# Local transformer: mixes and scores in two halves, the next layer's tables scaled one per tile, other orders of calls

## The chip, the cores and the metric

The program runs on all 8 cores of one Trainium2 chip. Its time is the device time of the slowest core, in microseconds. A core has TensorE (PE, with its weight loads PEld), VectorE (DVE), ScalarE (ACT), GpSimd (POOL), SyncE (SP, which here issues the DMAs) and a shared memory SBUF beside PSUM, into which PE writes.

## What is computed

Four pairs of an attention and a feed-forward part, each with a residual sum and a layer norm. The change touches the last part, a local transformer of DEPTH = 6 layers on the tokens of one sequence. Cut to what matters:

```python
for i in range(6):
    x = attn_layer(shift_tokens(x), Wqkv[i], q_scale[i], k_scale[i], Wo[i]) + x
    x = ffn_layer(shift_tokens(x), ln_g[i], ln_b[i], W1[i], b1[i], W2[i], b2[i]) + x

def attn_layer(x, Wqkv, qs, ksc, Wo):          # 16 heads of 64, windows of 32
    q, k, v = split(x @ Wqkv)
    q = l2norm(q) * qs;  k = l2norm(k) * ksc
    q = q * cos * scale + rotate_half(q) * sin * scale
    k = k * cos / scale + rotate_half(k) * sin / scale
    return local_attention(q, k, v) @ Wo       # softmax over own and previous window

def ffn_layer(x, g, b, W1, b1, W2, b2):
    a, gate = split((normalise(x) * g + b) @ W1 + b1)
    return a * gelu(gate) @ W2 + b2
```

The last kernel multiplies `cos * scale`, `sin * scale` and the two for the keys with the layer's `q_scale` and `k_scale` once a layer: these four products are the rotary tables (`ly.table`, 128 x 5 x 64 each).

## The kernel before, in words

Each core holds 5 tiles of 128 tokens (LT = 5), so the local transformer has 30 steps: step = 5 x layer + tile. `local_transformer` (from line 2429) writes for each engine a list of calls by hand: a prologue and then `body(step)`, in which the calls belong to different steps. In the body of step s the engines project and rotate step s + 2, turn and scale the keys and queries of s + 1 and take its scores, take the probabilities and the mix of step s, and do the feed-forward part of s - 1 and s - 2. Nothing but the order of these calls, and semaphores between engines, sets the order of the work. No planner is involved.

PE (body from line 2741): `project(step, n)` for n = 0 to 5 (line 2623: 128 x 512 each; n = 0, 1 keys, 2, 3 queries, 4, 5 values), `turn_probs`, `turn_keys`, `turn_queries` (transposes, line 2630), `mix` (probabilities by values, 128 small matmuls, line 2681), `ffn_out` (2721), `scores` (128 small matmuls on a mask, lines 2653 and 2659), `shifted` (turns x, 2610), `turn_mixed`, `ffn_turn` (2703), `out_project` (2697), `ffn_hidden` (2713). The bank in which a product of `turn` or of the feed-forward part is laid is one of two (`p_x`), each filled in a fixed order, and a fill waits until ACT or DVE has emptied the one before. `scores` waits for the queries' copies by ACT, for POOL's `keys_before` (s_kp) and for the emptied score banks; `ffn_hidden` writes into the same banks and waits for DVE's `diff` of the next step (s_sub).

DVE (body from 2911): `centre` (maximum and difference of the scores, 2833 and 2837, for two halves), `scale_keys` (the tile `kn`, 2825: both operands in SBUF), `shares` (sum of the probabilities, 2841, and its reciprocal), `result` (2858), `edge`, four `rotate` (two products each from PSUM and a table, 2803 and 2805), `ffn_product`, `ffn_moments`, two `norms` (sums of squares, 2812, and a floor), `normalise` (2853), `ffn_result` (2893), `ffn_normalise` (2877).

ACT (body from 3044) squares the projections (2964), copies turned tiles out of PSUM (2949), takes the exponentials (2981), the affine part `xn` (3016) and the gates (3023). Its list isn't changed.

POOL (body from 3151): `reciprocal_norms` (a power on 128 x 16, line 3100, 2.9 us), `scale_queries` (`qn`, 3107, both operands in SBUF), four `add` (3092), `ffn_bias`, `ffn_roots` (3134), `keys_before` (3119), and at tile 0 `scale_tables` (3086), which waits for the DMA of the next layer's scales (issued by SP in `next_layer`) and makes the four tables one behind the other. The four adds count on one semaphore, s_add, and the tables on another, s_table.

Of the kernel before, what the change touches and what calls it, by code (L numbers as in the profile page):

```python
# [10 lines left out]
ALU = mybir.AluOpType  # L11
# [3 lines left out]
P = 128  # L15
# [6 lines left out]
LT = 5  # L22
# [2406 lines left out]
def local_transformer(nc, g):  # L2429
# [4 lines left out]
    with Phase(nc, "loc") as ph:  # L2434
# [89 lines left out]
        with nc.Block() as block:  # L2524
# [75 lines left out]
            def _(pe):  # L2600
# [39 lines left out]

                def scores(step):
                    s = step % 2
                    for b in range(2):
                        pe.wait_ge(s_clean[b], filled(b, "QT", step))
                    pe.wait_ge(s_kp, step + 1)
                    if step > 0:
                        pe.wait_ge(s_sub, step * 2)
                    if step > 2:

                        pe.wait_ge(s_h, step - 2)  # L2650
                    later = min(tile(step), 1)
                    for half in range(2):
                        pe.matmul(p_s[half][:].rearrange("p (a k) -> p a k", k=SPAN), ident16[:],
                                  mask16[:, later:later + 1, :].to_broadcast([P, PAIRS, SPAN]), start=True, stop=False)
                    for pair in range(PAIRS):
                        for w in range(WINDOWS):
                            for half in range(2):
                                at = slice(half * LOCAL_DH, (half + 1) * LOCAL_DH)
                                mm = pe.matmul(p_s[half][w * WINDOW:(w + 1) * WINDOW, pair * SPAN:(pair + 1) * SPAN],
                                               qT[at, pair, w * WINDOW:(w + 1) * WINDOW],  # L2660
                                               kT[at, s, pair, w * WINDOW:w * WINDOW + SPAN], start=False, stop=(pair == PAIRS - 1))
                    mm.then_inc(s_s, 1)

# [3 lines left out]

                def mix(step):
                    s = step % 2
                    for b in range(2):  # L2670
                        pe.wait_ge(s_clean[b], filled(b, "PT", step))
                    pe.wait_ge(s_own[s], (step // 2 + 1) * OWN)
                    if step > 0:
                        pe.wait_ge(s_cross[1 - s], (step + 1) // 2 * CROSS)
                        pe.wait_ge(s_norm, step * 2)
                    pe.sem_inc(s_go, 1)
                    for pair in range(PAIRS):
                        for w in range(WINDOWS):
                            for half in range(2):
                                at = slice(half * SPAN, (half + 1) * SPAN)  # L2680
                                mm = pe.matmul(p_o[half][w * WINDOW:(w + 1) * WINDOW, pair * LOCAL_DH:(pair + 1) * LOCAL_DH],  # L2681
                                               pT[at, pair, w * WINDOW:(w + 1) * WINDOW],
                                               vw[at, s, w, pair * LOCAL_DH:(pair + 1) * LOCAL_DH], start=True, stop=True)
                    mm.then_inc(s_pv, 1)

# [38 lines left out]
                def prologue():  # L2724
# [10 lines left out]
                    pe.wait_ge(s_ready, 2)  # L2735
                    scores(0)
                    project(1, 4)
# [3 lines left out]
                def body(step):  # L2741
# [12 lines left out]
                    if there(step):  # L2754
                        mix(step)
                    if there(step - 2):
                        ffn_out(step - 2)
                    if there(step + 2):
                        project(step + 2, 3)
                    if there(step + 1):  # L2760
                        scores(step + 1)
                    if there(step + 3):
                        shifted(step + 3)
                    if there(step):
                        turn_mixed(step)
                    if there(step + 2):
                        project(step + 2, 4)
                    if there(step - 1):
                        ffn_turn(step - 1)
                    if there(step + 2):  # L2770
                        project(step + 2, 5)
                    if there(step):
# [7 lines left out]
            def _(dve):  # L2780
# [11 lines left out]
                def rotate(step, n):  # L2792
                    if tile(step) == 0 and n == 0:
                        dve.wait_ge(s_table, 4 * layer(step) + 4)
                    dve.wait_ge(s_sq, step * 4 + (n + 1))
# [115 lines left out]
                def body(step):  # L2911
                    if there(step):
                        centre(step)
                    if there(step + 1):
                        scale_keys(step + 1)
                    if there(step):
                        shares(step)
                    if there(step - 1):
                        result(step - 1)
                    if there(step + 3):  # L2920
                        edge(step + 3)
# [4 lines left out]
                    if there(step + 2):  # L2926
                        rotate(step + 2, 1)
                    if there(step - 1):
                        ffn_moments(step - 1)
                    if there(step + 2):  # L2930
                        rotate(step + 2, 2)
                        norms(step + 2, 0)
                    if there(step):
# [145 lines left out]
            def _(pool):  # L3079
                def scale_tables(n):  # L3080
                    pool.wait_ge(s_scales, 16 * n + 16)
                    if n > 1:

                        pool.wait_ge(s_mul, (n - 1) * LT * 4)
                    for i in range(4):
                        pool.tensor_tensor(ly.table[:, n % 2, i], rotary[:, i], ly.scales[:, n % 2, i:i + 1, :].to_broadcast([P, LT, LOCAL_DH]),
                                           ALU.mult).then_inc(s_table, 1)

# [47 lines left out]
                def prologue():  # L3136
                    pool.memset(zero[:], 0.0).then_inc(s_zero, 1)
                    pool.memset(vw[:, 0, 0, :], 0.0).then_inc(s_clear, 1)
                    pool.wait_ge(s_const, 32)
                    scale_tables(0)  # L3140
                    keys_before(0)
# [9 lines left out]
                def body(step):  # L3151
                    if there(step + 1):
                        reciprocal_norms(step + 1, 1)
                        scale_queries(step + 1)
                    if there(step + 2):
                        add(step + 2, 0)
                    if there(step - 1):
                        ffn_bias(step - 1)
                    if there(step + 2):
                        add(step + 2, 1)  # L3160
                    if there(step - 1):
                        ffn_roots(step - 1)
                    if there(step + 1):
                        keys_before(step + 1)
                    if there(step + 2):
                        add(step + 2, 2)
                        add(step + 2, 3)
                        reciprocal_norms(step + 2, 0)
                    if there(step) and tile(step) == 0 and layer(step) + 1 < DEPTH:
                        scale_tables(layer(step) + 1)  # L3170

# [210 lines left out]
```

## Time and profile before

| | |
|---|---|
| time, median of 3 runs | 1409.05 us (1407.57 to 1413.51) |
| the profiled execution | 1417.13 us |
| its span, the slowest core (core 6) | 1415.3 us |
| spans of the eight cores | 1389.8 to 1415.3 us |
| busy share of the span: PE, DVE, ACT, POOL | 84%, 69%, 55%, 36% |
| mean granted TensorE clock of core 6, of the others | 0.916; 0.919 to 0.925 |
| the local transformer on core 6 | about 772 to 1403 us |

A row of the timeline has the start in us from the span's start, the duration in us, the engine, the line of the kernel, the operation, the tile written and those read, their shapes, how many instructions are merged in the row, and in brackets how long the engine stood idle before it and whom it waited for. Ends of matmuls are modelled. The shares of the table are means over stages with different limits, so they say nothing about the stage in question; its own rows do.

### The profile page before, as it was taken

The page shows a single profiled execution, that of the slowest core. Times are in us where ns is not written, and L with a number is a line of the kernel's source. Part 1 is how long each engine was busy: PE and PEld are TensorE (multiplying, and loading weights), DVE is VectorE, ACT ScalarE, POOL GpSimd, SP SyncE. Part 2 cuts the span into 40 slices and gives each one's busy share as a digit, 9 for nine tenths or more (in the row PEclk, how much of TensorE's full clock was granted, in tenths as well). Part 3 has the DMA queues.
Part 4 walks back from the last instruction along what each step waited for, and adds up shares of the span by engine and source line. Part 5 has one row for each costly group of instructions (what it writes and reads, how often), then busy time and mean ns, then how long its engine had stood idle before and what let it go on. Part 6 is the DMA issues. An engine that isn't in the chain of part 4 may idle for free. (4 is left out here: it accounts for less than half of the span.)

```text
span 1415.3 us, 39130 instructions; the slowest of 8 cores (1389.8 to 1415.3 us)
## 1 busy us (share of the span) xinstructions
PE 1186.7 (84%) x15647; PEld 820.0 (58%) x15647; DVE 973.3 (69%) x2047; ACT 783.0 (55%) x1297; POOL 502.5 (36%) x420
## 2 busy tenths in 40 slices
PE   5999999994849998788575779989888899898984
PEld 3566666663526775566343456666666666566663
DVE  2788888884357425666344778888888778778862
ACT  2788888883313433355322456666756666566662
POOL 0000000002100003100104877777777767776740
PEclk7899999997768999799676899999999999999996
DMA  5400000001300000000200224333333333333220
GB/s 165 114 19 20 20 20 19 20 12 33 103 3 1 1 0 1 1 3 3 87 17 1 56 70 101 78 87 97 88 95 81 91 79 88 84 86 78 65 66 14
DMA packets 70805, 73.17 MB, mean 52 GB/s; under 512 B 25867, under 2 KB 44577, under 8 KB 70370
## 3 DMA queue, kind: packets, MB, share of 16 engines
q1 hardware_dynamic: 70626, 70.68, 19.4%
q8 instruction: 125, 2.05, 0.6%
q14 instruction: 54, 0.44, 0.1%
HBM read 34.39 MB, written 2.95 MB: 26 GB/s over the span
## 5 line engine op out<-in xcount | busy, mean ns | idle before, releaser
L3092 POOL TENSOR_TENSOR loc_rot<-loc_rot,loc_part 128x512 f32<-128x512 f32 x120 | 153.7, 1282 | 140.7 <-DVE loc_part L2805 140.7
L2623 PE MATMUL loc_p_w<-local_wqkv,loc_sT 128*128 128x512 f32 x360 | 195.6, 628 | 3.7 <-DVE loc_part L2805 2.2
L634 DVE CUSTOM_DVE_ANT_0 att_biased<-att_p_s,time_bias 128x1024 f32<-128x1024 f32 x128 | 156.3, 1222 | 43.5 <-ACT att_probs L684 28.3
L3100 POOL TENSOR_TENSOR loc_rnorm<-loc_floor,minus_half 128x16 f32<-128x16 f32 x60 | 173.6, 2906 | 0.2
L684 ACT ACTIVATE att_probs<-att_biased,att_least 128x1024 f32<-128x1024 f32 x128 | 147.5, 1152 | 46.6 <-DVE att_least L634 42.6
L575 PE MATMUL att_p_t<-ident,att_probs 128*128 128x128 f32 x1024 | 142.6, 277 | 6.8 <-DVE att_pT L642 5.4
L2803 DVE TENSOR_TENSOR loc_rot<-loc_p_w,local_table 128x512 f32<-128x512 f32 x120 | 82.6, 689 | 92.0 <-ACT loc_square L2964 78.4
L575 PEld LDWEIGHTS att_p_t<-ident,att_probs 128*128 128x128 f32 x1024 | 118.3, 142 | 43.2 <-issue 15.8
L2964 ACT ACTIVATE loc_square<-loc_p_w 128x512 f32<-128x512 f32 x120 | 69.3, 606 | 93.9 <-PE loc_p_w L2623 93.9
L721 POOL COPY att_v<-v_all 128x64 f32<-128x64 f32 x16 | 3.8, 238 | 272.0 <-PE att_p_o L587 272.0
L642 DVE COPY att_pT<-att_p_t 128x512 f32<-128x512 f32 x128 | 87.8, 686 | 3.0 <-PE att_p_t L575 3.0
L566 PE MATMUL att_p_s<-k_pair,q_pair 72*128 72x512 bf16 x256 | 81.9, 403 | 6.0 <-PEq L390 5.5
L707 ACT ACTIVATE att_pT<-att_p_t 128x512 f32<-128x512 f32 x128 | 75.4, 589 | 14.3 <-PE att_p_t L575 10.6
L2805 DVE TENSOR_TENSOR loc_part<-loc_p_w,local_table 128x512 f32<-128x512 f32 x120 | 81.5, 680 | 0.0
L2812 DVE TENSOR_REDUCE loc_power<-loc_square 128x8 f32<-128x512 f32 x120 | 76.0, 674 | 0.0
L2697 PEld LDWEIGHTS loc_p_x<-local_wo,loc_oT 128*128 128x128 f32 x480 | 59.8, 196 | 14.5 <-issue 14.5
L587 PE MATMUL att_p_o<-att_pT,att_v 128*32 128x512 f32 x512 | 68.0, 604 | 0.0
L2623 PEld LDWEIGHTS loc_p_w<-local_wqkv,loc_sT 128*128 128x128 f32 x360 | 58.9, 204 | 14.2 <-DVE loc_part L2805 6.8
L566 PEld LDWEIGHTS att_p_s<-k_pair,q_pair 72*128 72x128 bf16 x256 | 30.3, 160 | 58.7 <-DVE att_least L634 38.6
L2681 PE MATMUL loc_p_o<-loc_vw,loc_pT 64*32 64x64 f32 x3840 | 51.7, 230 | 11.4 <-issue 10.5
L1282 PE MATMUL route_p_hid<-xT,expert_w 128*128 128x512 f32 x128 | 61.0, 621 | 0.0
L1299 PEld LDWEIGHTS route_p_out<-expert_w,route_hidden 128*128 128x128 f32 x496 | 57.4, 192 | 4.8 <-issue 4.8
(426 smaller groups left out, 2548.2 us busy)
## 6 DMA issues: line engine op xcount, KB each, us to landing
loc_vw<-loc_v SPq DMA_DIRECT2D x478, 64.0 KB, 2.0
local_wqkv<-in_L_ffn_Wqkv SPq DMA_DIRECT2D x36, 256.0 KB, 3.9
local_wo<-in_L_ffn_Wo SPq DMA_DIRECT2D x6, 512.0 KB, 4.2
q_pair<-q_terms SPq DMA_DIRECT2D x48, 48.0 KB
k_pair<-k_terms SPq DMA_DIRECT2D x48, 48.0 KB
local_w<-in_L_ffn_W1p SPq DMA_DIRECT2D x6, 384.0 KB, 3.3
prj_xT<-in_L_attn_xT SPq DMA_DIRECT2D x2, 1024.0 KB, 9.4
expert_w<-in_L_ffn_w SPq DMA_DIRECT2D x1, 2048.0 KB, 10.7
```

Of the source, the lines that this page charges most:

```text
L566: mm = pe.matmul(p_s[t % 2][:, n * CH:(n + 1) * CH], queries, at(k, n * CH, CH), start=True, stop=True)
L575: mm = pe.transpose(p_t[n][:, j * P:(j + 1) * P], probs[:, t % 2, kt * P:(kt + 1) * P], g.ident[:])
L634: dve.tensor_tensor_reduce(biased[:, t % 2, :], p_s[t % 2][:], g.time_bias[:, TB - 1 - t:TB - 1 - t + SEQ], 1.0, -NEG, ALU.add, ALU.min, l ...
L642: dve.tensor_copy(pT[:, t // MIXED_TILES, HALF:KT, t % MIXED_TILES * P:(t % MIXED_TILES + 1) * P], p_t[1][:].rearrange("p (k q) -> p k q", ...
L684: act.activation(probs[:, t % 2, :], biased[:, t % 2, :], ACT.Exp, bias=least[:, t % 2:t % 2 + 1], scale=-1.0)\
L707: act.activation(pT[:, t // MIXED_TILES, 0:HALF, t % MIXED_TILES * P:(t % MIXED_TILES + 1) * P], p_t[0][:].rearrange("p (k q) -> p k q", q ...
L2623: pe.matmul(p_w[n % 2][:], sT[:, step % 2, 0:P], ly.wqkv[:, side(step), m * CH:(m + 1) * CH], start=True, stop=True)\
L2803: dve.tensor_tensor(rot[:, m], of, cos.to_broadcast([P, HH, LOCAL_DH]), ALU.mult)
L2805: dve.tensor_tensor(part[:, m].rearrange("p h (a d) -> p h a d", a=2), swapped, sin.rearrange("p b (a d) -> p b a d", a=2).to_broadcast([P ...
L2812: dve.tensor_reduce(power[:, m * HH:(m + 1) * HH], square[:, m], AX.X, ALU.add).then_inc(s_red, 1)
L3092: pool.tensor_tensor(rot[:, m], rot[:, m], part[:, m], ALU.add).then_inc(s_add, 1)
L3100: pool.tensor_tensor(rnorm[:, half], floor_[:, half], g.minus_half[:, 0:LOCAL_HEADS], ALU.pow).then_inc(s_pow, 1)
```

## The change

In words: `mix` and `scores` of PE get a parameter `part` and do four pairs of heads each; `ffn_out` of step s - 2 stands between the two halves of `mix`. The halves of `scores` stand side by side. Behind the scores, project 4 goes ahead of `turn_mixed` and project 5 ahead of `ffn_turn`. DVE does `shares` and `result` ahead of `scale_keys`, and the first `norms` ahead of `ffn_moments` and the third `rotate`. POOL scales one table in the body of each tile 0 to 3, the keys' two first; the rotation with n = 0 of a new layer waits for two tables and that with n = 2 for four. POOL's second `add` goes behind the fourth, and `ffn_roots` directly behind `ffn_bias`. ACT's and SP's lists stay as they are.

```diff
-                def scores(step):
+                def scores(step, part):
                     s = step % 2
-                    for b in range(2):
-                        pe.wait_ge(s_clean[b], filled(b, "QT", step))
-                    pe.wait_ge(s_kp, step + 1)
...
+                    pe.wait_ge(s_clean[part], filled(part, "QT", step))
+                    if part == 0:
+                        pe.wait_ge(s_kp, step + 1)
...
-                    for pair in range(PAIRS):
+                    for pair in range(4 * part, 4 * part + 4):
...
-                def mix(step):
+                def mix(step, part):
...
                     if there(step):
-                        mix(step)
+                        mix(step, 0)
                     if there(step - 2):
                         ffn_out(step - 2)
+                    if there(step):
+                        mix(step, 1)
                     if there(step + 2):
                         project(step + 2, 3)
                     if there(step + 1):
-                        scores(step + 1)
+                        scores(step + 1, 0)
+                        scores(step + 1, 1)
                     if there(step + 3):
                         shifted(step + 3)
+                    if there(step + 2):
+                        project(step + 2, 4)
                     if there(step):
                         turn_mixed(step)
                     if there(step + 2):
-                        project(step + 2, 4)
+                        project(step + 2, 5)
                     if there(step - 1):
                         ffn_turn(step - 1)
-                    if there(step + 2):
-                        project(step + 2, 5)
                     if there(step):
                         out_project(step)
...
-                    if tile(step) == 0 and n == 0:
-                        dve.wait_ge(s_table, 4 * layer(step) + 4)
+                    if tile(step) == 0 and n % 2 == 0:
+                        dve.wait_ge(s_table, 4 * layer(step) + 2 + n)
...
                         centre(step)
-                    if there(step + 1):
-                        scale_keys(step + 1)
-                    if there(step):
                         shares(step)
                     if there(step - 1):
                         result(step - 1)
+                    if there(step + 1):
+                        scale_keys(step + 1)
...
                         rotate(step + 2, 1)
+                        norms(step + 2, 0)
                     if there(step - 1):
                         ffn_moments(step - 1)
                     if there(step + 2):
                         rotate(step + 2, 2)
-                        norms(step + 2, 0)
...
-                def scale_tables(n):
+                def scale_table(n, i):
...
-                    for i in range(4):
-                        pool.tensor_tensor(ly.table[:, n % 2, i], rotary[:, i], ly.scales[:, n % 2, i:i + 1, :].to_broadcast([P, LT, LOCAL_DH]),
-                                           ALU.mult).then_inc(s_table, 1)
+                    i = (i + 2) % 4
+                    pool.tensor_tensor(ly.table[:, n % 2, i], rotary[:, i], ly.scales[:, n % 2, i:i + 1, :].to_broadcast([P, LT, LOCAL_DH]),
+                                       ALU.mult).then_inc(s_table, 1)
...
                         scale_queries(step + 1)
+                    if there(step) and tile(step) in (1, 2, 3) and layer(step) + 1 < DEPTH:
+                        scale_table(layer(step) + 1, tile(step))
                     if there(step + 2):
                         add(step + 2, 0)
                     if there(step - 1):
                         ffn_bias(step - 1)
-                    if there(step + 2):
-                        add(step + 2, 1)
-                    if there(step - 1):
                         ffn_roots(step - 1)
                     if there(step + 1):
                         keys_before(step + 1)
                     if there(step + 2):
                         add(step + 2, 2)
                         add(step + 2, 3)
+                        add(step + 2, 1)
                         reciprocal_norms(step + 2, 0)
                     if there(step) and tile(step) == 0 and layer(step) + 1 < DEPTH:
-                        scale_tables(layer(step) + 1)
+                        scale_table(layer(step) + 1, 0)
```

## Rows read from the trace of the kernel before

**Rows 1.** Timeline of core 6, DVE, starts of one instruction of each step
```profile
1000.30 1.21 DVE L2841 TENSOR_REDUCE loc_total<-loc_probs 128x16 f32<-128x1024 f32 x1
1019.42 1.21 DVE L2841 TENSOR_REDUCE loc_total<-loc_probs 128x16 f32<-128x1024 f32 x1
1041.25 1.21 DVE L2841 TENSOR_REDUCE loc_total<-loc_probs 128x16 f32<-128x1024 f32 x1
1060.89 1.21 DVE L2841 TENSOR_REDUCE loc_total<-loc_probs 128x16 f32<-128x1024 f32 x1
```

**Rows 2.** Timeline of core 6, the members of a plain step's loop
```profile
1000.24 1.60 PE L2713 MATMUL loc_p_s<-loc_xn,local_w 128*128 128x128 f32 x12 [0.69 <-ACT loc_xn L3016]
...
1005.97 1.09 ACT L2964 ACTIVATE loc_square<-loc_p_w 128x512 f32<-128x512 f32 x2
...
1006.61 0.69 DVE L2803 TENSOR_TENSOR loc_rot<-loc_p_w,local_table 128x512 f32<-128x512 f32 x1 [1.15 <-ACT loc_square L2964]
...
1017.60 0.69 DVE L2837 TENSOR_TENSOR loc_diff<-loc_p_s,loc_top 128x512 f32<-128x512 f32 x1
...
1018.32 0.63 ACT L2981 ACTIVATE loc_probs<-loc_diff 128x512 f32<-128x512 f32 x1 [0.61 <-DVE loc_diff L2837]
...
1022.50 0.69 DVE L2803 TENSOR_TENSOR loc_rot<-loc_p_w,local_table 128x512 f32<-128x512 f32 x1 [1.26 <-ACT loc_square L2964]
```

**Rows 3.** The same plain step, the instructions that the change moves
```profile
1006.98 1.76 PE L2681 MATMUL loc_p_o<-loc_vw,loc_pT 64*32 64x64 f32 x128
...
1009.20 0.57 POOL L3134 TENSOR_TENSOR loc_f_rstd<-loc_f_var,minus_half 128x1 f32<-128x1 f32 x1
...
1009.71 0.40 POOL L3119 COPY loc_kT<-loc_kT 128x256 f32<-128x256 f32 x1
...
1011.29 1.28 DVE L2853 TENSOR_TENSOR loc_o<-loc_p_o,loc_share 128x512 f32<-128x512 f32 x2
...
1014.04 1.27 POOL L3092 TENSOR_TENSOR loc_rot<-loc_rot,loc_part 128x512 f32<-128x512 f32 x1 [2.70 <-DVE loc_part L2805]
...
1015.27 2.92 POOL L3100 TENSOR_TENSOR loc_rnorm<-loc_floor,minus_half 128x16 f32<-128x16 f32 x1
...
1016.72 1.95 PE L2697 MATMUL loc_p_x<-local_wo,loc_oT 128*128 128x128 f32 x16
```

**Rows 4.** The step behind it, in which POOL scales the tables
```profile
1020.16 3.33 POOL L3086 TENSOR_TENSOR local_table<-local_rotary,local_scales 128x320 f32<-128x320 f32 x4 [1.97 <-DMA local_scales<-in_L_ffn_scales]
...
1023.45 2.89 POOL L3100 TENSOR_TENSOR loc_rnorm<-loc_floor,minus_half 128x16 f32<-128x16 f32 x1
...
1026.42 1.90 POOL L3107 TENSOR_TENSOR loc_qn<-loc_rot,loc_rnorm 128x1024 f32<-128x1024 f32 x1
...
1028.38 1.97 PE L2630 MATMUL loc_p_x<-ident,loc_qn 128*128 128x128 f32 x8 [3.09 <-POOL loc_qn L3107]
```

**Rows 5.** Busy time by stretch: us, PE, PEld, DVE, ACT, POOL, granted clock, DMA, GB/s
```profile
1000.30:1019.40 19.10, 17.53 (x339) 12.59 (x339) 16.41 (x34) 12.99 (x25) 12.79 (x10) 1.00 0.31 74
1019.40:1041.25 21.85, 17.73 (x333) 12.71 (x334) 16.53 (x35) 12.99 (x25) 18.44 (x15) 0.92 0.35 96
...
1283.60:1305.10 21.50, 19.18 (x339) 13.72 (x339) 16.55 (x35) 12.96 (x25) 13.96 (x11) 0.92 0.30 73
```

**Rows 6.** DVE and POOL side by side; last two: duration ns min/median/max, first and last start
```profile
999.03 2.90 POOL L3100 TENSOR_TENSOR loc_rnorm<-loc_floor,minus_half 128x16 f32<-128x16 f32 x1
999.16 1.23 DVE L2825 TENSOR_TENSOR loc_kn<-loc_rot,loc_rnorm 128x1024 f32<-128x1024 f32 x1
...
821.07 4.31 POOL L3086 TENSOR_TENSOR local_table<-local_rotary,local_scales 128x320 f32<-128x320 f32 x4
821.19 1.82 DVE L2825 TENSOR_TENSOR loc_kn<-loc_rot,loc_rnorm 128x1024 f32<-128x1024 f32 x1 [0.27 <-POOL loc_rnorm L3100]
...
L3092 POOL TENSOR_TENSOR loc_rot<-loc_rot,loc_part x120: 1263/1272/2342, 777.9 to 1357.0; 128x512 f32<-128x512 f32 x120
...
L3107 POOL TENSOR_TENSOR loc_qn<-loc_rot,loc_rnorm x30: 1900/1902/2782, 790.3 to 1364.1; 128x1024 f32<-128x1024 f32 x30
```

More of the change, by code:

```diff
@@ L2639, in turn_queries @@
                     turn("QT", step, lambda pair: qn[:, 2 * pair:2 * pair + 2, :].rearrange("p h d -> p (h d)"))
-                def scores(step):
+                def scores(step, part):
                     s = step % 2
-                    for b in range(2):
-                        pe.wait_ge(s_clean[b], filled(b, "QT", step))
-                    pe.wait_ge(s_kp, step + 1)
[L2646 to L2654, printed above, removed]
-                    for pair in range(PAIRS):
+                    pe.wait_ge(s_clean[part], filled(part, "QT", step))
+                    if part == 0:
+                        pe.wait_ge(s_kp, step + 1)
+                        if step > 0:
+                            pe.wait_ge(s_sub, step * 2)
+                        if step > 2:
+                            pe.wait_ge(s_h, step - 2)
+                        later = min(tile(step), 1)
+                        for half in range(2):
+                            pe.matmul(p_s[half][:].rearrange("p (a k) -> p a k", k=SPAN), ident16[:],
+                                      mask16[:, later:later + 1, :].to_broadcast([P, PAIRS, SPAN]), start=True, stop=False)
+                    for pair in range(4 * part, 4 * part + 4):
                         for w in range(WINDOWS):
@@ L2661, in scores @@
                                                kT[at, s, pair, w * WINDOW:w * WINDOW + SPAN], start=False, stop=(pair == PAIRS - 1))
-                    mm.then_inc(s_s, 1)
+                    if part == 1:
+                        mm.then_inc(s_s, 1)
                 def turn_probs(step):
@@ L2666, in turn_probs @@
                     turn("PT", step, lambda pair: probs[:, pair].rearrange("p h k -> p (h k)"))
-                def mix(step):
+                def mix(step, part):
                     s = step % 2
[L2670 to L2677, printed above, removed]
+                    pe.wait_ge(s_clean[part], filled(part, "PT", step))
+                    if part == 0:
+                        pe.wait_ge(s_own[s], (step // 2 + 1) * OWN)
+                        if step > 0:
+                            pe.wait_ge(s_cross[1 - s], (step + 1) // 2 * CROSS)
+                            pe.wait_ge(s_norm, step * 2)
+                        pe.sem_inc(s_go, 1)
+                    for pair in range(4 * part, 4 * part + 4):
                         for w in range(WINDOWS):
@@ L2683, in mix @@
                                                vw[at, s, w, pair * LOCAL_DH:(pair + 1) * LOCAL_DH], start=True, stop=True)
-                    mm.then_inc(s_pv, 1)
+                    if part == 1:
+                        mm.then_inc(s_pv, 1)
                 def turn_mixed(step):
@@ L2735, in prologue @@
                     pe.wait_ge(s_ready, 2)
-                    scores(0)
+                    scores(0, 0)
+                    scores(0, 1)
                     project(1, 4)
@@ L3139, in prologue @@
                     pool.wait_ge(s_const, 32)
-                    scale_tables(0)
+                    for i in range(4):
+                        scale_table(0, i)
                     keys_before(0)
```

## The prediction

> **What bounds the kernel now.** I read the page first for the stages, then the starts of one instruction that comes once a step, then the timeline of one plain step and of the step in which POOL scales tables, then who waited for whom. The program has many stages; the change touches the last, the local transformer: 30 steps (6 layers x 5 tiles) of a software pipeline, from about 772 to 1403 us of a span of 1415.3 us. DVE's sum over probabilities (line 2841) comes once a step: from 1000.30 to 1019.42 a plain step takes 19.1 us; the step behind it takes 21.83 us and the next 19.64 [rows 1]. So there are two questions: what sets 19.1, and what adds 2.73 + 0.54 us to the pair.
>
> **A plain step** is a closed loop through three engines [rows 2]. DVE ends the second `diff` at 1017.60 + 0.69 = 1018.29. ACT takes its exponential (1018.32, 0.63) and then makes `xn`; PE starts the hidden layer right behind that, 0.69 us idle for it (one step earlier, at 1000.24), and behind that on its queue stand project 0, the turned probabilities, project 1 and the turned keys; ACT copies the keys and squares the second projection (1005.97); DVE, idle 1.15 us for that, rotates it (1006.61). From there DVE doesn't wait again until the next second `diff` at 1017.60: 11.7 us of back-to-back work. 1006.61 - 999.19 (the `diff` end, one period earlier) = 7.4 us through ACT and PE, + 11.7 = 19.1. PE and POOL have gaps elsewhere, so only this loop counts.
>
> **The table step.** At tile 0 of layers 0 to 4 POOL scales the next layer's tables behind the first reciprocal norms: it waits 1.97 us for the scales' DMA, then four multiplications take 3.33 us (1020.16). The second norms (2.89) start at 1023.45 instead of 1018.2, the scaled queries (1.90) at 1026.42, and PE, which could turn queries at about 1025.3, stands 3.09 us until 1028.38 [rows 4]. The granted TensorE clock is 1.00 in the plain step and 0.92 in the table step [rows 5], that is a part of it at 1.2 instead of 2.4 GHz, behind the long idle: this lies in the step's excess too.
> What the five pairs of steps cost over 2 x 19.1 us: the pair shown is 21.83 + 19.64 - 38.2 = 3.27 [rows 1]; read in the same way on this core the five are 3.29, 1.23, 3.27, 4.38, 4.78 = 16.95 us. On the other seven cores the same sum is 10.5 to 15.9; the mean of all eight is 13.4 us.
>
> **The change, part by part.**
> **Tables, one per tile.** At tile 0 one piece stays behind the first norms, at tiles 1, 2, 3 one piece goes behind the scaled queries and ahead of the first add. Instructions and bytes are the same (four times 3.33 / 4 = 0.83 us). At tiles 1 to 3 the cover is POOL's wait for DVE: POOL then has the queries ready at about 1024.3 (below), a piece to 1025.1, add 0 to 1026.4, bias to 1026.9, and then stands until the moments at 1029.2. Cost nothing; with that cover gone it would be 0.83 each, 15 times. The rotation's new waits (half the tables at n = 0, all at n = 2) fall 4 us after the last piece. Cost nothing. At tile 0: below.
>
> **POOL, add 1 behind add 3.** Before: add 3 at 1014.04, norms at 1015.27 (2.92) [rows 3]. After: add 3, add 1 (1.27), norms 1016.5 to 1019.4, second norms to 1022.3, queries to 1024.25. PE needs them at 1025.1 (the plain step) to 1025.3, so 0.85 us remain of what was 2. No cost in a plain step, but this is the thinnest slack of the new order.
> In a table step the first norms end at 1019.4, the DMA lands at 1020.16, one piece to 1021.0, norms to 1023.9, queries to 1025.8: PE waits 0.6 to 0.8 us instead of 3.1. If DVE's `kn`, now at 1020.7, runs beside that piece, it is dearer: the one time both met, four pieces took 4.31 instead of 3.33 us and `kn` 1.82 instead of 1.23 [rows 6], so up to 1.0 more. What is late next: the mixed values would be ready 0.3 us after DVE wants them (1011.29 + 19.1) and so up to 0.55 us of the step is lost. Bounds 0 to 0.55 a layer, 0 to 2.7 in all; I take 0.9.
>
> **DVE, shares and result ahead of scale_keys.** The shares need the second exponential (1018.32 + 0.63 = 1018.95), which `kn` used to cover: DVE idles 0.7 us, then sum 1.21, reciprocal 0.25, result 0.23, `kn` 1.23 to about 1021.9, edge 0.15. The next rotation anyway waits for ACT until 1022.50, idle 1.26 [rows 2]. Cost nothing, 0.5 us left. PE wants `kn` 1.6 us ahead of the squares at 1005.97 + 19.1, at about 1023.4: covered.
>
> **DVE, first norms ahead of the moments.** Same instructions between the same two points of the loop, so 11.7 us stay. But the moments now end at 1006.61 + 1.2 (two products) + 1.65 (norms) + 0.7 = 1010.15, the root follows at 1010.2 instead of 1009.20, and keys_before, which waited behind it on POOL, ends at 1011.1 instead of 1010.1 [rows 3]. The scores wait for it.
>
> **PE.** mix in two halves with ffn_out between: the first half (0.85 of 1.76) ends at 1007.85, ffn_out has to wait 0.3 for ACT's copy of the queries, the second half ends about 1009.75: 1.1 later than 1008.7, but DVE wants it at 1011.29 [rows 3]. Project 3 comes 0.4 later; its square had 0.7 to 1.3 us of room. The scores start at 1011.2, 0.85 later than before, end at 1013.4, DVE wants them at 1015.56. Behind them project 4 now stands ahead of the turned mixed values, and hides PE's two short waits for x and for ACT, as project 5 ahead of ffn_turn hides one for DVE. out_project ends at about 1018.25 instead of 1018.67 [rows 3], and `xn` frees PE at 1000.24 + 19.1 = 1019.3: the slack grows from 0.6 to 1.0. Scores in two halves stand side by side: nothing. Sum for a plain step: 0.
>
> **Prologue and tail.** The very first rotation is released by ACT's square, which ends behind the fourth table: no gain. The tail is a serial chain with the same members.
>
> **Sum.** Saved -13.4 (mean of the cores; -16.95 on the profiled one), left over in the table steps +0.9, plain steps 0: -12.5. The profiled execution took 1417.13 us, 1.8 outside its span; it lies 8 us above the median 1409.05, and the slowest core is the one with the dearest table steps. Its own sum would be 1417.1 - 16.95 + 0.9 = 1401. Against the median I take the mean: 1409.05 - 12.5 = **1396.5 us**.
>
> **The rivals.**
> *Only the wait goes.* The excess of a pair was 1.0 us at its cheapest (on other cores, with the same 3 us wait) and 4.8 at its dearest, and the dear ones have a lowered granted clock [rows 5]. If clock drops fall elsewhere instead, 5 x 1.0 is saved: 1404. For it: a step from 1283.6 to 1305 without tables took 21.5 at clock 0.92 [rows 5]. Against: it is one such step, and four of the five table pairs are dear. Chance 0.2.
> *`kn` is locked out.* `kn` reads two SBUF operands and now starts in the middle of POOL's second norms. If it had to wait for their end (1022.3) it would end at 1023.5, 0.1 to 0.2 past PE's and the loop's need: 28 steps x 0.2 = 5.6, 1402. Against: at 999.16 `kn` started 0.13 us behind POOL's norms and took its plain 1.23 [rows 6]. The Trainium skill, "SBUF — State Buffer", section "SBUF: two separate sides", says that such a VectorE operation and a GpSimd operation exclude each other for a whole instruction. By that rule the later one waits; the trace doesn't bear it out for the norms, but does show a price beside the tables. Chance 0.07.
> *POOL becomes the loop (slower).* From DVE's fourth rotation over add 3, add 1, two norms, queries, PE's turn, mix, ffn_out, mix to DVE's normalise and the fourth rotation again: 10.3 + about 6.8 = 17.1 us, 2.0 below 19.1. If DVE beside it stretches POOL's adds and queries, this loop sets the step. The slowest single cases were an add of 2.34 instead of 1.27 and queries of 2.78 instead of 1.90 [rows 6]; two such adds and the queries make +3.0 a step, 1.0 over the slack, x 28 = +28, against -13: 1424. It is slower than before from 2.5 us of stretch a step. Against: the plain durations are the median over all steps. Chance 0.05.
> The forecast (1390 to 1401.9): 0.68.
>
> **How the numbers follow.** A measurement of this kernel tells 0.5% (7 us) from no change, so faster means below 1402. Forecast 0.68 and a part of the first two rivals 0.05: faster 0.73. Rest of these: same 0.21. Slower 0.06. Range: down to 1390 (the profiled core's 17 us and more), up to 1405 (the first rival); the slower case is left out.
>
> **What the changed profile would show.** Right: a plain step of 19.1; table pairs within 1 us of 38.2; PE's wait for the queries under 1 us, five times; POOL idle in front of the root; scores behind keys_before by 0.6 us; granted clock of the local stage near 1.00. Wrong: plain steps over 19.3 (then see who releases the rotations and PE's queries), a `kn` or an add of twice its length, or the dear steps still there without POOL's tables.

## The result, and the profile after

| | before | after |
|---|---|---|
| ratio of the times, after to before | | 1.0035 (95% interval 1.0019 to 1.0051) |
| median of 11 runs each | 1409.18 us | 1414.94 us |
| the profiled execution's slowest core | 1415.3 us (core 6) | 1411.7 us (core 5) |
| spans of the eight cores | 1389.8 to 1415.3 us | 1405.7 to 1411.7 us |
| a plain step of the local transformer | 19.10 us | 19.92 us |

The kernel became slower by 0.35% (about 5 us), where 12.5 us of gain were forecast. That is less than the 0.5% which the prediction called no change, but the interval leaves zero out, and no gain is in it. (The medians are of all runs; the ratios leave out runs in which some cores showed a lowered granted clock and took longer.) The timeline of DVE on core 5 after the change, starts of the once-a-step sum (now line 2847), which answers [rows 1]:

```profile
1015.32 1.22 DVE L2847 TENSOR_REDUCE loc_total<-loc_probs 128x16 f32<-128x1024 f32 x1 [0.70 <-ACT loc_probs L2986]
1035.23 1.22 DVE L2847 TENSOR_REDUCE loc_total<-loc_probs 128x16 f32<-128x1024 f32 x1 [0.69 <-ACT loc_probs L2986]
1055.16 1.22 DVE L2847 TENSOR_REDUCE loc_total<-loc_probs 128x16 f32<-128x1024 f32 x1 [0.69 <-ACT loc_probs L2986]
```

These are the step with the first table and the one behind it: 19.91 and 19.93 us, against 21.83 and 19.64 before. The dear steps are gone. But the plain steps take 19.92 us too, 0.82 more than the 19.10 of before. Busy time by stretch over the same two steps (columns as in [rows 5]):

```profile
1015.30:1035.30 20.00, 17.66 (x339) 12.44 (x338) 17.30 (x34) 12.86 (x25) 15.74 (x13) 1.00 0.33 87
1035.30:1055.20 19.90, 17.32 (x338) 12.37 (x338) 17.14 (x34) 12.74 (x25) 15.10 (x12) 1.00 0.37 98
```

The granted clock is 1.00 throughout, and DVE is busy for 17.2 us a step, where it was 16.4 [rows 5]. So DVE got more work, or longer work, without one instruction more. The timeline of the plain step in front shows where, with POOL beside it:

```profile
1009.16 1.27 DVE L2818 TENSOR_REDUCE loc_power<-loc_square 128x8 f32<-128x512 f32 x2
...
1009.33 2.50 POOL L3097 TENSOR_TENSOR loc_rot<-loc_rot,loc_part 128x512 f32<-128x512 f32 x2 [1.40 <-DVE loc_part L2811]
1010.47 0.17 DVE L2824 TENSOR_SCALAR loc_floor<-loc_power 128x16 f32<-128x16 f32 x1
1010.55 1.43 DVE L2883 SCALAR_TENSOR_TENSOR loc_f_normed<-loc_rows,loc_f_mean_var,loc_f_rstd 128x128 f32<-128x128 f32 x1
1011.78 2.96 POOL L3105 TENSOR_TENSOR loc_rnorm<-loc_floor,minus_half 128x16 f32<-128x16 f32 x1
```

The adds 3 and 1 (one row, x2) now run back to back until 1011.83, and `f_normed` (the feed-forward part's `ffn_normalise`), the last instruction of the loop's DVE part in front of the maxima, takes 1.43 us and ends at 1011.98, just behind them. What it took in all 30 steps (duration ns min/median/max, first and last start), first after, on core 5:

```profile
L2883 DVE SCALAR_TENSOR_TENSOR loc_f_normed<-loc_rows,loc_f_mean_var,loc_f_rstd x30: 342/1420/1430, 831.1 to 1393.2; 128x128 f32<-128x128 f32 x30
```

and before, on core 6:

```profile
L2877 DVE SCALAR_TENSOR_TENSOR loc_f_normed<-loc_rows,loc_f_mean_var,loc_f_rstd x30: 339/368/377, 837.2 to 1396.1; 128x128 f32<-128x128 f32 x30
```

1.05 us more by the medians, on the loop, in nearly every step. The loop's DVE part, from the second rotation to the second `diff`, was 1006.61 to 1017.60 = 10.99 us [rows 2]. After it is:

```profile
1002.05 0.69 DVE L2809 TENSOR_TENSOR loc_rot<-loc_p_w,local_table 128x512 f32<-128x512 f32 x1 [1.15 <-ACT loc_square L2969]
...
1013.94 0.69 DVE L2843 TENSOR_TENSOR loc_diff<-loc_p_s,loc_top 128x512 f32<-128x512 f32 x1
```

1013.94 - 1002.05 = 11.89 us in this step of core 5; in the plain step of core 3 it is 11.80 (1021.96 to 1033.76), which is the most frequent value, 0.81 more than before. 0.24 of the 1.05 is missing, a second effect (e6 below).

**The two readings used from here on.** Both are from the one profiled execution of each kernel. *Plain step*: the most frequent distance of two starts of the sum (before, 103 of 216 lie within 0.15 us of it; after, 183). *Excess*: the 27 distances behind the first, added up, less 27 plain steps, mean of eight cores: what single steps cost on top. Before: 17.3 us, 13.4 of them in the table pairs. After: 2.1 us, 0.1 of them in the table pairs. The balance to the start of step 28: 27 x 0.82 = +22.1, excess -15.2, first steps -1.5, sum +5.4 us; the ratio says +4.9. So beside the plain step the change gained 16.7 us, more than the forecast's 12.5 (a part of it only because a longer step hides stalls, see e1), while the longer plain steps cost 22.1.

### The profile page after: what moved, and what is told of

Its sections match the earlier page's. It is cut to its first block and busy times, and to the rows that moved or that the text cites. A ratio compares the mean times of both kernels' runs of the same rounds, so it can differ in the third digit from the quotient of the medians.

```text
span 1411.7 us, 39115 instructions; the slowest of 8 cores (1405.7 to 1411.7 us)
## 1 busy us (share of the span) xinstructions
PE 1178.8 (84%) x15647; PEld 812.2 (58%) x15647; DVE 995.3 (71%) x2047; ACT 775.9 (55%) x1297; POOL 508.8 (36%) x420
## 5 line engine op out<-in xcount | busy, mean ns | idle before, releaser
L2623 PE MATMUL loc_p_w<-local_wqkv,loc_sT 128*128 128x512 f32 x360 | 192.6, 619 | 4.6 <-DVE loc_part L2811 2.6
L2715 PE MATMUL loc_p_s<-loc_xn,local_w 128*128 128x128 f32 x360 | 49.2, 288 | 26.5 <-ACT loc_xn L3021 26.3
L3112 POOL TENSOR_TENSOR loc_qn<-loc_rot,loc_rnorm 128x1024 f32<-128x1024 f32 x30 | 63.8, 2125 | 2.4
L2715 PEld LDWEIGHTS loc_p_s<-loc_xn,local_w 128*128 128x128 f32 x360 | 43.9, 197 | 31.4 <-ACT loc_xn L3021 31.4
L2699 PE MATMUL loc_p_x<-local_wo,loc_oT 128*128 128x128 f32 x480 | 61.5, 283 | 0.1
```

The source lines that it names most:

```text
L2623: pe.matmul(p_w[n % 2][:], sT[:, step % 2, 0:P], ly.wqkv[:, side(step), m * CH:(m + 1) * CH], start=True, stop=True)\
L2715: mm = pe.matmul(bank[:, f * P:(f + 1) * P], ly.w1[:, side(step), (first + f) * P:(first + f + 1) * P], xn[:], start=True, stop=True)
```

## The experiments

**Theory L:** POOL's add shuts `f_normed` out for as long as it runs; what moved it there is the second add's new place. **Rival O:** the new orders on DVE and PE cost the 0.8 us, and `f_normed` is a symptom. All ratios are to the kernel before, run beside the experiment on the same chip. Its median there was 1411.63 us for e1 to e4, 1412.75 for e5, e6, e8 and e9, and 1413.65 for e7 and e10 to e12, so the medians of the table are compared by the ratios only.

| run | plain step | excess | median | ratio (95% interval) |
|---|---|---|---|---|
| before | 19.10 | 17.3 | 1409.18 | |
| after | 19.92 | 2.1 | 1414.94 | 1.0035 (1.0019 to 1.0051) |
| e1 second add back | 18.87 | 8.6 | 1395.18 | 0.9866 (0.9842 to 0.9890) |
| e2 before, second add moved | 20.01 | 15.2 | 1433.25 | 1.0134 (1.0096 to 1.0172) |
| e3 f_normed as tensor_scalar | 19.86 | 1.3 | 1416.27 | 1.0024 (1.0005 to 1.0044) |
| e4 before, tables one per tile | 19.10 | 13.0 | 1405.64 | 0.9939 (0.9910 to 0.9967) |
| e5 e1, PE's old order | 18.87 | 20.3 | 1405.33 | 0.9960 (0.9942 to 0.9979) |
| e6 e1, first norms back | 19.10 | 2.0 | 1392.61 | 0.9879 (0.9848 to 0.9910) |
| e7 e1, tables at tile 0 | 18.87 | 21.9 | 1412.06 | 0.9992 (0.9971 to 1.0014) |
| e8 e1, moments early | 18.25 | 12.6 | 1384.54 | 0.9815 (0.9786 to 0.9844) |
| e9 after, second add behind the power | 18.87 | 10.0 | 1394.59 | 0.9894 (0.9859 to 0.9929) |
| e10 e1, mix whole | 18.87 | 12.4 | 1401.62 | 0.9921 (0.9887 to 0.9954) |
| e11 before, PE's new order | 19.10 | 14.0 | 1408.12 | 0.9962 (0.9940 to 0.9984) |
| e12 e8, no table at tile 0 | 18.25 | 6.4 | 1383.40 | 0.9773 (0.9722 to 0.9825) |

**e1, the second add back in front of ffn_roots:**

```diff
                         ffn_bias(step - 1)
+                    if there(step + 2):
+                        add(step + 2, 1)
+                    if there(step - 1):
                         ffn_roots(step - 1)
...
                         add(step + 2, 3)
-                        add(step + 2, 1)
```

> The changed kernel with POOL's second add back in front of ffn_roots, all else as changed. In the changed kernel a plain step takes 19.92 us instead of 19.10, and f_normed on DVE (two SBUF tensors) takes 1.42 us instead of 0.37, from the start of its block until just behind the end of POOL's last add (1009.33 + 2.50 = 1011.83; f_normed ends 1011.98). Theory L (POOL's add shuts f_normed out, and f_normed lies on the loop): f_normed back to 0.37, plain step 19.92 - 1.05 = 18.87, time 1414.9 - 28 x 1.05 = 1385 to 1388 us. Rival O (the new order on DVE and the halves on PE cost the 0.8 us, f_normed is only a symptom): plain step stays at 19.7 to 19.9, 1410 to 1415 us.

Timeline of e1, core 7:

```profile
1001.41 1.27 POOL L3097 TENSOR_TENSOR loc_rot<-loc_rot,loc_part 128x512 f32<-128x512 f32 x1 [1.31 <-DVE loc_part L2811]
1002.64 0.37 DVE L2883 SCALAR_TENSOR_TENSOR loc_f_normed<-loc_rows,loc_f_mean_var,loc_f_rstd 128x128 f32<-128x128 f32 x1
1002.64 2.91 POOL L3105 TENSOR_TENSOR loc_rnorm<-loc_floor,minus_half 128x16 f32<-128x16 f32 x1
```

`f_normed` is short again, the plain step is 18.87 as theory L had it, and rival O falls: with all of the new orders of DVE and PE in place the step is shorter than before. This one call turns 1.0035 into 0.9866. The time of 1385 to 1388 was missed: 27 x 1.05 = 28.4 us of steps went, but the excess rose from 2.1 to 8.6. The longer plain steps had hidden that much: PE's idle time for which the profile shows no cause was 17.5 us after the change and 20.0 in e1, nearly the same, and in e1 the steps with over 0.5 us of it hold 6.2 of the 8.6.

**e2, the mirror: the kernel before with the second add behind the fourth,** nothing else.

```diff
-                    if there(step + 2):
-                        add(step + 2, 1)
-                    if there(step - 1):
                         ffn_roots(step - 1)
...
                         add(step + 2, 3)
+                        add(step + 2, 1)
```

> The kernel before with one edit: the second add goes behind the fourth (and ffn_roots directly behind ffn_bias). Theory L: f_normed 1.42 us, plain step 19.1 + 1.05 = 20.1 us or 0.1 to 0.3 more, as kn now also waits for the later norms; time about 1409 + 29 = 1438 us (1432 to 1446). Rival O: the step stays at 19.1 and the time within 4 us of 1409.

```profile
1013.85 2.49 POOL L3092 TENSOR_TENSOR loc_rot<-loc_rot,loc_part 128x512 f32<-128x512 f32 x2 [2.81 <-DVE loc_part L2805]
...
1015.07 1.41 DVE L2877 SCALAR_TENSOR_TENSOR loc_f_normed<-loc_rows,loc_f_mean_var,loc_f_rstd 128x128 f32<-128x128 f32 x1
```

The same 1.41 us (timeline of core 4) in the old order of everything else, and 20.01 us a step. The time is 1.3% over before, about 19 us (14 to 24 by the interval) and not 29: the step grew by 0.91 and not 1.05, as the floor of the first norms is short here (0.17 instead of 0.41 us), and the longer step hid 2 us of the excess. (1.05 less 0.24 would be 0.81; the other 0.1 us was not traced.)

**e3 and e9, what shuts out what.** e3 takes the second SBUF tensor away from `f_normed`:

```diff
-                    dve.scalar_tensor_tensor(out=f_normed[:], in0=rows[:, s, :], scalar=f_mean_var[:, s, 0:1], in1=f_rstd[:].to_broadcast([P, D]),
-                                             op0=ALU.subtract, op1=ALU.mult).then_inc(s_fn, 1)
+                    dve.tensor_scalar(f_normed[:], rows[:, s, :], f_mean_var[:, s, 0:1], f_rstd[:], ALU.subtract, ALU.mult).then_inc(s_fn, 1)
```

> The changed kernel with f_normed made by a tensor_scalar (mean and reciprocal root as two scalars per partition) instead of a scalar_tensor_tensor whose second SBUF tensor is the broadcast root: same result, same place, same POOL order. If a second SBUF tensor is what POOL's add shuts out: f_normed about 0.3 us beside the add, plain step 18.9, time 1385 to 1388. If this form is shut out too (the floors of the norms, a tensor_scalar, took 0.41 instead of 0.17 us beside an add in the kernel before): f_normed still 1.4, step 19.9, 1415. Rival O: f_normed short, yet the step at 19.7 or more.

```profile
1015.23 2.49 POOL L3096 TENSOR_TENSOR loc_rot<-loc_rot,loc_part 128x512 f32<-128x512 f32 x2 [1.42 <-DVE loc_part L2811]
1016.45 1.35 DVE L2883 TENSOR_SCALAR loc_f_normed<-loc_rows,loc_f_mean_var,loc_f_rstd 128x128 f32<-128x128 f32 x1
```

No escape: a tensor_scalar from SBUF to SBUF is shut out as well (core 0; median 1.36 us, and about 0.34 where no add runs). Yet the two TENSOR_REDUCEs of the norms, which also read SBUF, took their 1.27 us beside the same adds, as DVE's operations on PSUM did.

e9 keeps the changed kernel but for POOL's `add(step + 2, 1)`, which goes behind `reciprocal_norms(step + 2, 0)`; scale_keys waits for all four adds.

> The changed kernel with POOL's second add one place later, behind the first norms' power instead of in front of it (DVE's scale_keys then waits for all four adds). f_normed then runs beside the power, which touches 16 elements a partition. Theory L as an exclusion by operation: the add shuts f_normed out, the power doesn't: f_normed 0.37, plain step 18.87, 1395 (up to 1400, as the queries are as late as in the changed kernel). If any POOL work there shuts it out: f_normed 1.4 or more, step 19.9 or more, 1415.

```profile
1001.33 1.27 POOL L3097 TENSOR_TENSOR loc_rot<-loc_rot,loc_part 128x512 f32<-128x512 f32 x1 [1.31 <-DVE loc_part L2811]
1002.55 0.37 DVE L2883 SCALAR_TENSOR_TENSOR loc_f_normed<-loc_rows,loc_f_mean_var,loc_f_rstd 128x128 f32<-128x128 f32 x1
1002.56 2.91 POOL L3105 TENSOR_TENSOR loc_rnorm<-loc_floor,minus_half 128x16 f32<-128x16 f32 x1
1005.44 1.27 POOL L3097 TENSOR_TENSOR loc_rot<-loc_rot,loc_part 128x512 f32<-128x512 f32 x1
```

Beside the power, 2.9 us long but on 16 elements a partition, `f_normed` takes 0.37 (core 2), and the queries, as late as in the changed kernel, do no harm: 18.87 us a step. Here both start within 0.01 us of each other, so these rows alone don't say what a power that is already running does. In one step of the kernel before `f_normed` starts well inside it, on each of the eight cores, and takes 0.35 us (core 6):

```profile
1156.83 2.92 POOL L3100 TENSOR_TENSOR loc_rnorm<-loc_floor,minus_half 128x16 f32<-128x16 f32 x1
1157.17 0.35 DVE L2877 SCALAR_TENSOR_TENSOR loc_f_normed<-loc_rows,loc_f_mean_var,loc_f_rstd 128x128 f32<-128x128 f32 x1 [0.26 <-issue]
```

So neither the queries' lateness nor POOL being busy costs anything; the add beside `f_normed` does.

**e6, the missing 0.24 us.** Before, the first norms stood behind the third rotation, where POOL's third add runs. e6 is e1 with `norms(step + 2, 0)` back there.

> The kernel with the second add back at its place, and the first norms on DVE back behind the third rotation, where POOL's third add runs. Theory L says that the floor (a tensor_scalar from SBUF to SBUF) is shut out by that add, as in the kernel before, where it took 0.41 instead of 0.17 us: floor 0.4, plain step 18.87 + 0.24 = 19.1, time 1395 + 28 x 0.24 = 1402. Without such a lock the move is neutral: step 18.87, 1395.

```profile
1002.97 1.27 POOL L3097 TENSOR_TENSOR loc_rot<-loc_rot,loc_part 128x512 f32<-128x512 f32 x1
1003.87 0.40 DVE L2824 TENSOR_SCALAR loc_floor<-loc_power 128x16 f32<-128x16 f32 x1
```

The floor ends at 1004.27, the add at 1004.24 (core 0): shut out again, 0.40 instead of 0.17, and the step is 19.10. The new place on DVE shortens the plain step by 0.23. The time missed the 1402: it is 1392.6, and its ratio lies inside e1's interval, since the excess fell from 8.6 to 2.0 as the steps grew by 27 x 0.23 = 6.2. So the shorter step isn't seen in the time. PE stood 14.9 us for nothing that the profile shows in e6 and 20.0 in e1 (mean of the cores, 820 to 1335 us), which fits stalls that cost more when the step is short, but no run separates this.

**e4, e7: the tables.** e4 is the kernel before with scale_table, its calls and the rotations' waits from the change, nothing else; e7 is e1 with four calls at tile 0 and none at tiles 1 to 3.

> The kernel before with only the tables scaled one per tile (and the rotations' waits for them). Tests the gain of the forecast by itself: plain step 19.1, the five pairs of steps with tables within 1 us of 38.2, PE's wait for the queries under 1 us at each; time 1409.2 - 13.4 + 0.9 = 1396.7 us (1393 to 1400). Rival 'only the wait goes': 1404, with as many steps of 20 us and more as before.

> The kernel with POOL's second add back at its place (step 18.87, 1395 us) and all four tables again at tile 0. If the tables cost what the forecast said, independent of the rest: 13.4 us more, less what the new orders hide: 1402 to 1409, PE's wait for the queries 3 to 4 us at each of the five places. If most of the dear steps come from PE's own stalls (tables alone had brought only about 6 to 8 us of time and left 13.0 of 17.3 us of excess): 1399 to 1402.

PE's wait for the queries, mean of the cores from 820 to 1335 us: 12.1 us before, 1.1 in e4, 13.4 in e7. Alone, the tables gave 0.6% (about 8.6 us, 4.7 to 12.7 by the interval). Their pairs still had 7.3 us of excess after 13.4, though PE's wait was gone: nearer to the rival "only the wait goes" than to the forecast. In the new orders they are worth 0.9866 against 0.9992, about 18 us, above the 7 to 14 expected of e7, and the excess differs by 13.3 us.

**e5, e10, e11: PE's order.** e5 is e1 with the whole of PE's block of the kernel before, e11 the kernel before with PE's block of the change, and e10:

```diff
                         mix(step, 0)
+                        mix(step, 1)
                     if there(step - 2):
                         ffn_out(step - 2)
-                    if there(step):
-                        mix(step, 1)
```

> The kernel with POOL's second add back at its place (step 18.87, 1395 us), and on PE the whole order of the kernel before: mix and scores in one, ffn_out behind the mix, project 4 behind the turned mixed values, project 5 behind ffn_turn. Theory L: PE's order isn't on the loop, the plain step stays 18.87; only the room in front of ffn_hidden shrinks by about 0.4 us, so PE's stalls show a little more: 0 to 4 us slower, 1395 to 1399. Rival (PE's halves carry the gain of the plain step): step back at 19.1, 1401 or more.

> The kernel before with PE's new order alone (POOL, DVE and tables as before). By the theory that this order gives PE 0.4 to 0.7 us more room in front of ffn_hidden, so that its stalls of up to 2.2 us and its waits for the queries cost less, at an unchanged plain step of 19.1: 6 to 10 us faster than the kernel before, 1400 to 1404. If its worth comes only with the shorter step: 1409.

> The kernel with the second add back, and the mix in one again with ffn_out behind it; the projects stay ahead of the turns as changed. PE's whole old order had cost 10 us at an unchanged plain step of 18.87 (1405 against 1395). If the room in front of ffn_hidden is what counts, the two moved projects give it and the halves take 0.3 us of it away (ffn_out waits for ACT's copy of the queries): 1391 to 1395. If the halves carry the gain (PE's stalls inside the mix are better placed): 1400 to 1405.

Waits of PE in e10, core 2, 860 to 1340 us (us in total, times, longest):

```profile
PE loc_p_s L2659 <- issue: 13.1, 9, 2.1
PE loc_p_s L2653 <- issue: 9.2, 16, 0.7
PE loc_p_o L2682 <- issue: 8.5, 7, 1.4
```

and in e1, core 7, 860 to 1350 us:

```profile
PE loc_p_s L2659 <- issue: 16.7, 10, 2.1
...
PE loc_p_o L2682 <- issue: 2.2, 5, 0.6
```

`issue` is idle time of PE for which the profile shows nothing that it waits for. Nearly all of it lies before masks, scores and mixes. Over all of PE's instructions, mean of the eight cores from 820 to 1335 us, it is 38.9 us in e10, 20.0 in e1 with the halves, 34.3 in e5, and 16.0 and 12.9 in the kernel before and e11. The plain step is 18.87 in all of e1, e5 and e10, so PE's order doesn't set it, though the loop passes through PE. Single stalls are up to 2.5 us long. In e1 the 86 of 216 steps with over 0.5 us of them hold 6.2 of the 8.6 us of excess; that the stalls cause it is argued from this, not shown. The account of the room in front of `ffn_hidden` (the moved projects give it, the halves take 0.3 back) failed: e5 lost 13 us and not 0 to 4, and e10 lost about 8 us (0.9921 against 0.9866, the intervals just overlap; 3.8 us of the excess) where none was expected; e11's 5 us lie just short of the 6 to 10. What causes an `issue` stall was not measured; the old order of PE shows 16.0 us of it at a step of 19.10 and 34.3 at 18.87 (e5), so the long runs of small matmuls alone don't explain it.

**e8 and e12, a version that beats both.** With `ffn_moments` in DVE's idle time in front of the second rotation:

```diff
                         ffn_product(step - 2)
+                    if there(step - 1):
+                        ffn_moments(step - 1)
                     if there(step + 2):
                         rotate(step + 2, 1)
                         norms(step + 2, 0)
-                    if there(step - 1):
-                        ffn_moments(step - 1)
```

> The kernel with the second add back, and DVE's ffn_moments (0.56 us) ahead of the second rotation, in DVE's 1.15 us of idle time in front of it. If the loop is what sets the step (DVE from the second rotation to the second diff is one part of it), the step falls by 0.5 to 18.3 to 18.4, less if the DMA of rows lands late; PE, at 17.5 us busy a step, then has almost no room left and its stalls show more: 1382 to 1390. If PE or POOL sets the step by now, it stays at 18.8, 1395.

```profile
1009.53 0.29 DVE L2870 BATCH_NORM_STATS2 loc_f_moments<-loc_rows 128x6 f32<-128x128 f32 x1 [0.15 <-DMA loc_rows<-x_tok]
...
1010.52 0.69 DVE L2809 TENSOR_TENSOR loc_rot<-loc_p_w,local_table 128x512 f32<-128x512 f32 x1 [0.29 <-ACT loc_square L2969]
```

The idle time in front of the rotation falls from 1.15 to 0.29 us (core 1), the step to 18.25: the loop sets the step down to there. e12 moves the first table to tile 1:

```diff
+                        if tile(step) == 1:
+                            scale_table(layer(step) + 1, 0)
                         scale_table(layer(step) + 1, tile(step))
...
-                    if there(step) and tile(step) == 0 and layer(step) + 1 < DEPTH:
-                        scale_table(layer(step) + 1, 0)
```

> The kernel with the moments early (step 18.25, 1384.5 us), and no table at tile 0: the first goes beside the second at tile 1. There PE still waited up to 2.1 us for the queries at up to four places, and POOL 9.5 us for the DMA of the scales. Expected: that wait gone, table pairs at 2 us of excess in all instead of 5.3, 1380 to 1383. If PE's stalls take the freed time: 1384.

PE's wait for the queries is gone on all cores, the table pairs have 1.1 us of excess instead of 6.8. 0.9773 is the lowest ratio of all the runs, though its interval overlaps that of e8, so that e12 is faster than e8 isn't shown; both are faster than the kernel before by their intervals.

## Why the prediction was wrong, point by point

- **The loop of a plain step: right.** e1, e2, e6, e8 and e9 change its DVE part and the step follows.
- **"POOL, add 1 behind add 3 ... No cost in a plain step": this is the step that failed.** It followed the add down POOL's own queue to the queries and PE's wait for them, where there was room indeed (0 us of cost, e9). It never asked what DVE does while the add runs. It is `f_normed`, 1.42 instead of 0.37 us, on the part of the loop that I had called back-to-back. Price: 28.4 us of plain steps against e1, of which about 24 show in the time (1.0035 against 0.9866). Without this move, and with the first norms at their old place (e6), the plain step is the forecast 19.10 and the time 17 us below before (0.9879).
- **The rule was in the text, at the wrong place.** The rival "`kn` is locked out" cites the Trainium skill, "SBUF — State Buffer", section "SBUF: two separate sides": such a VectorE operation and a GpSimd operation exclude each other for a whole instruction. The trace agrees for the adds; for the power (e9, [rows 6]) it doesn't. `kn` did begin within the power and took its 1.21 us; `f_normed` has two SBUF operands as well, and ran into the add. Laying each of DVE's instructions beside each of POOL's moved ones gives 19.10 + 1.05 for `f_normed` - 0.23 for the floor = 19.92, the step that was measured. `kn` did take over 1.9 us in 11 of 240 steps after the change, held off by POOL's scaled queries and not by the norms: a second meeting that the forecast hadn't looked at. The steps with it hold 0.1 us of the excess there, and 1.7 of the 8.6 in e1.
- **"DVE, first norms ahead ... 11.7 us stay": off by 0.23.** The floor had been shut out by the third add, 0.41 instead of 0.17, and the move freed it (e6).
- **Tables, the term of -13.4: the wait went as forecast** (12.1 to 1.0 us), and the table pairs' excess went to 0.1 in the changed kernel. But the term was mis-sized on its own: alone it is about 8.6 us of time (e4), and the pairs kept 7.3 of their 13.4 us of excess; with PE's new order and the short step it is 18 (e7). What makes the pairs dear beside PE's wait wasn't found.
- **PE's order at 0: mis-sized.** It is worth 5 us alone (e11) and 13 in e1 (e5); the plain step is the same with and without it, so it lies in the excess. The forecast had left the excess outside the tables aside.
- **Left over at tile 0, 0.9 us: inside its bounds of 0 to 2.7** (table pairs 0.1 us of excess after; 2.7 at the shorter step of e1).
- **The slower case** (POOL's loop, 0.05) had stretched adds and queries in view, not the stretched DVE instruction.

## What to carry to other kernels

When an elementwise GpSimd instruction is moved, lay it beside VectorE's row and ask which VectorE instruction from SBUF to SBUF it will now overlap, and whether that one is on the loop; the reverse too. A shorter plain step can expose stalls that a longer one hid: sum the step and the excess separately, as 28 us of shorter steps in e1 brought 6.5 us of new excess, and in e6 a longer step cost no time that the runs show. Here `ffn_out` between the two halves of the mix halved PE's unexplained idle time (e10 against e1); whether that holds for other runs of small matmuls wasn't tried.

## What the runs showed of the hardware

- POOL's tensor_tensor add (128 x 512, both operands in SBUF, 1.27 us) holds off DVE's scalar_tensor_tensor and tensor_scalar from SBUF to SBUF until it ends: 1.42 and 1.36 us for 128 x 128 instead of 0.37 and 0.34, 0.40 for 128 x 16 instead of 0.17.
- It doesn't hold off DVE's tensor_reduce from SBUF, nor its reads of PSUM.
- POOL's power on 128 x 16 (2.9 us) holds off neither `f_normed` (0.35 to 0.37) nor `kn` (1.21 to 1.23).
- The exclusion works both ways, and who started first goes on. POOL's queries (`qn`, 128 x 1024), which after the change start while `kn` runs in 179 of 240 steps, take 2.17 us (median of these) instead of 1.90, and end 1.76 us behind the end of `kn` in every one. Where `kn` starts while the queries run (11 of 240 steps after, 31 in e1), it takes 2.0 to 2.9 us after the change instead of 1.21 and ends 1.08 us behind them. First a step of core 0, then one of core 3, after the change:

```profile
1036.86 1.21 DVE L2831 TENSOR_TENSOR loc_kn<-loc_rot,loc_rnorm 128x1024 f32<-128x1024 f32 x1
1037.66 2.17 POOL L3112 TENSOR_TENSOR loc_qn<-loc_rot,loc_rnorm 128x1024 f32<-128x1024 f32 x1
...
956.16 1.90 POOL L3112 TENSOR_TENSOR loc_qn<-loc_rot,loc_rnorm 128x1024 f32<-128x1024 f32 x1
956.78 2.37 DVE L2831 TENSOR_TENSOR loc_kn<-loc_rot,loc_rnorm 128x1024 f32<-128x1024 f32 x1
```

- The time of being held off stands inside the duration of the instruction, not as idle time in front of it: after the change `f_normed` starts at 1010.55 with no wait shown and lasts until 0.15 us behind the add's end.
